# Weight loads cut into pieces between the transposing DMAs, an earlier first residual, and a shared expert in groups of 512 tokens

## What was changed

Each expert load is now three DMAs issued in three turns, one behind the two transposing DMAs of a turn: experts 2 and 3 in turns 0 to 5 (before: all six ahead of turn -2, the first that turns queries), experts 4 to 7 in turns 8 to 10 of layers 0 to 3, and the shared expert in turns 79 to 81. A layer's weights go in three pieces in turns 11 to 13 (before: stage and expert together behind the second-last turn of a layer). GpSimd's last EXPERT turns are unrolled, and the first four of eight accumulating DMAs are issued from turns 84, 86, 88 and 90 on. VectorE takes the first six statistics in turns 90 to 95. The shared expert works on 8 groups of 512 tokens: one chunk of 128 hidden columns for 512 tokens in each up step (12 matmuls of 512 columns and not 24 of 256), and the down products of a group come behind the up steps of the next one.

```diff
                     pair(h, PLAIN)
-                with eng.Fori(0, XPER // 2) as b:
-                    pair(eng.snap(b + start), LAST, eng.snap(b + (XALL - XPER) // 2))
+                if unroll == 0:
+                    with eng.Fori(0, XPER // 2) as b:
+                        pair(eng.snap(b + start), LAST, eng.snap(b + (XALL - XPER) // 2))
+                else:
+                    for t in range(ITEMS - AHEAD - XPER, ITEMS - AHEAD):
+                        one(t, t % 2, LAST, t + XALL - ITEMS + AHEAD)
+                        hook(t)
...
-                sp.dma_start(Wst[:, 0:WQKV].rearrange("p (k n) -> p k n", k=KH),
-                             w_qkv[l].rearrange("(k p) n -> p k n", p=P)).then_inc(s_wstage, 16)
-                sp.dma_start(Wst[:, WQKV:].rearrange("p (k n) -> p k n", k=KH),
-                             w_out[l].rearrange("(k p) n -> p k n", p=P)).then_inc(s_wstage, 16)
+                for k in range(KH):
+                    if part in (None, k):
+                        sp.dma_start(Wst[:, k * 3 * D:(k + 1) * 3 * D], w_qkv[l, k * P:(k + 1) * P, :]).then_inc(s_wstage, 16)
+                if part in (None, KH):
+                    sp.dma_start(Wst[:, WQKV:].rearrange("p (k n) -> p k n", k=KH),
+                                 w_out[l].rearrange("(k p) n -> p k n", p=P)).then_inc(s_wstage, 16)
...
-            for e in range(2, 4):
-                load_expert(e)
             stage_rows(1)
             for l in range(DEPTH):
                 first = NB * l
-                turns(first - 2, 0)
-                if l:
-                    install(l, 3)
-                turns(first - 1, 1)
-                if l == DEPTH - 1:
-                    for ready in (s_wq, s_wk, s_wv, s_wo):
-                        sp.wait_ge(ready, 32 * DEPTH)
-                    load_expert(E)
-                with sp.Fori(first // 2, (first + NB) // 2 - 2) as h:
-                    for p in range(2):
-                        turns(sp.snap(h * 2 + p), p)
-                turns(first + NB - 4, 0)
-                if l + 1 < DEPTH:
-                    for j in range(3):
-                        install(l + 1, j)
-                turns(first + NB - 3, 1)
-                if l + 2 < DEPTH:
-                    stage(l + 2)
-                    stage_rows(l + 2)
-                if l + 4 < E:
-                    sp.wait_ge(s_xlo, NB // 2 * l + XEARLY + 1)
-                    load_expert(l + 4)
+                for i in range(-2, NB - 2):
+                    turns(first + i, i % 2)
+                    if l and i == -2:
+                        install(l, 3)
+                    if l == DEPTH - 1 and -1 <= i < 2:
+                        if i == -1:
+                            for ready in (s_wq, s_wk, s_wv, s_wo):
+                                sp.wait_ge(ready, 32 * DEPTH)
+                        load_expert(E, i + 1)
+                    if l == 0 and 0 <= i < 6:
+                        load_expert(2 + i // 3, i % 3)
+                    if l + 4 < E and 8 <= i < 11:
+                        if i == 8:
+                            sp.wait_ge(s_xlo, NB // 2 * l + XEARLY)
+                        load_expert(l + 4, i - 8)
+                    if l + 2 < DEPTH and 11 <= i < 14:
+                        stage(l + 2, i - 11)
+                        if i == 13:
+                            stage_rows(l + 2)
+                    if l + 1 < DEPTH and i == NB - 4:
+                        for j in range(3):
+                            install(l + 1, j)
...
-            item_loop(pool, one, AHEAD, between={g - 7: partial(first_root, g) for g in range(1, 4)})
             h0v = h0_rows.rearrange("(t p) d -> p t d", p=P)
-            pool.wait_ge(s_h0st[3], 16)
 
             def add_h0(g):
 
                 pool.wait_ge(s_x, ITEMS + (GT // TB) * (g + 1))
                 x4 = slice(GT * g, GT * (g + 1))
                 pool.dma_start(X[:, x4, :], h0v[:, x4, :], accum_op=ALU.add).then_inc(s_h0add[g], 16)
+
+            def add_first():
+                pool.wait_ge(s_h0st[3], 16)
+                add_h0(0)
+
+            item_loop(pool, one, AHEAD, between={g - 7: partial(first_root, g) for g in range(1, 4)} |
+                      {ITEMS - 12: add_first} | {ITEMS - 12 + 2 * g: partial(add_h0, g) for g in range(1, 4)}, unroll=XPER)
 
             def root(g):
 
...
                                                 out_offset=bass.IndirectOffsetOnAxis(ap=sloti[:, g % ROWS, c, t:t + 1], axis=0))\
                             .then_inc(s_scat[g % ROWS], 16)
 
-            add_h0(0)
-            add_h0(1)
+            add_h0(4)
             root(0)
-            add_h0(2)
             root(1)
+            add_h0(5)
             low(0)
-            add_h0(3)
             root(2)
-            add_h0(4)
+            low(1)
             root(3)
-            low(1)
-            add_h0(5)
+            add_h0(6)
             root(4)
             low(2)
-            add_h0(6)
             add_h0(7)
             root(5)
             low(3)
...
-            def up_shared(i, half):
-                g, t0 = i // 2, 2 * (i % 2)
-                up(i, half, E, lambda b, k: xT[g % RING][:, t0:t0 + 2, b, k, :])
+            def up_shared(g, c):
+
+                n = HC * g + c
+                if n >= 2:
+                    pe.wait_ge(s_g, n - 1)
+                for w in range(2):
+                    n_ = 0
+                    for a, b in PARTS:
+                        for k in range(KH):
+                            last = mm(pb[2 * (c % 2) + w][:, :].rearrange("p (t n) -> p t n", t=GT),
+                                      cols(a, E, 2 * k + w, c * P, P),
+                                      xT[g % RING][:, :, b, k, :], start=(n_ == 0), stop=(n_ == 5))
+                            n_ += 1
+                last.then_inc(s_h12, 1)
+
+            def down_shared(i):
+
+                g = i // 2
+                pe.wait_ge(s_glo, HC * (g + 1))
+                if i >= 2:
+                    pe.wait_ge(s_acc, i - 1)
+                for w in range(2):
+                    n_ = 0
+                    at = (2 * (i % 2) + w) * P
+                    for a, b in PARTS:
+                        for c in range(HC):
+                            last = mm(pb[4 + i % 2][:, w * D:(w + 1) * D], gShl[:, a, c, at:at + P], cols(b, E, KH * 2 + c // 2, c % 2 * D, D),
+                                      start=(n_ == 0), stop=(n_ == 11))
+                            n_ += 1
+                last.then_inc(s_y, 1)
...
-            up_shared(1, 0)
+            up_shared(0, 2)
             ranks(0)
-            up_shared(1, 1)
-            down(0, 0, E)
+            up_shared(0, 3)
             ranks(1)
             gates_of(2)
             for g in range(1, NG):
-                up_shared(2 * g, 0)
-                down(2 * g - 1, 1, E)
-                up_shared(2 * g, 1)
+                up_shared(g, 0)
+                down_shared(2 * g - 2)
+                up_shared(g, 1)
+                down_shared(2 * g - 1)
                 if g + 1 < NG:
                     ranks(g + 1)
-                up_shared(2 * g + 1, 0)
-                down(2 * g, 0, E)
-                up_shared(2 * g + 1, 1)
+                up_shared(g, 2)
+                up_shared(g, 3)
                 if g + 2 < NG:
                     gates_of(g + 2)
...
-            gate(0, 0, 0)
+            silu_of(0, 0)
+            high_shared(0, 0)
             high(2)
             share_exp(0)
-            gate(0, 0, 1)
+            silu_of(1, 1)
+            high_shared(0, 1)
             share_exp(1)
             high(3)
-            gate(1, 1, 0)
-            gate(1, 1, 1)
+            silu_of(2, 0)
+            high_shared(0, 2)
+            silu_of(3, 1)
+            high_shared(0, 3)
             for g in range(1, NG):
                 if g + 1 < NG:
                     share_exp(g + 1)
-                gate(2 * g, 0, 0)
+                silu_of(HC * g, 0)
                 if g + 3 < NG:
                     high(g + 3)
-                gate(2 * g, 0, 1)
-                gate(2 * g + 1, 1, 0)
-                gate(2 * g + 1, 1, 1)
-
+                silu_of(HC * g + 1, 1)
+                for c in range(HC):
+                    if c >= 2:
+                        silu_of(HC * g + c, c % 2)
+                    high_shared(g, c)
...
-                                                **{ITEMS - 5 + g: partial(stats_of, g) for g in range(5)}})
+                                                **{ITEMS - 6 + g: partial(stats_of, g) for g in range(6)}})
...
-            gate(0, 0)
+            gate_shared(0, 0)
             choose(0)
-            gate(0, 1)
-            stats_of(5)
+            gate_shared(0, 1)
             choose(1)
             rank(0)
-            gate(1, 0)
-            share(0, 0)
-            gate(1, 1)
+            gate_shared(0, 2)
+            gate_shared(0, 3)
             rank(1)
             stats_of(6)
             stats_of(7)
```

(94 more changed lines are left out.)

## The program it belongs to

```python
h = jnp.take(W.T, ids, axis=0)                      # 4096 tokens x 256
a = layernorm(h)
for l in range(6):                                  # attention
    r = a
    q, k, v = split(layernorm(a, gamma[l], beta[l]) @ w_qkv[l], 3)
    q, k = softmax(q, axis=1), softmax(k, axis=2)   # over tokens, over channels
    ctx = einsum('bic,bjc->bij', k, v)
    a = einsum('bic,bij->bjc', q, ctx) @ w_out[l] + b_out[l] + r
h = h + a                                           # the first residual
x = layernorm(h)
w = softmax over the top 2 of x @ gate_w            # 8 experts, zero elsewhere
out = sum over experts of swiglu(x, ew1, ew2, ew3) * w
out = out + swiglu(x, sw1, sw2, sw3)                # shared expert, hidden 512
h = h + out
```

## Baseline

| what | value |
|---|---|
| median of 3 runs | 1507.23 us (1504.76 to 1515.43) |
| profiled execution, its own time | 1501.51 us |
| span of its trace | 1499.6 us |
| TensorE matmul busy | 1285.8 us (86%) |
| VectorE busy | 1044.8 us (70%) |
| GpSimd busy | 960.9 us (64%) |
| ScalarE busy | 832.4 us (56%) |
| DMA queue of SyncE and ScalarE (q1) | 117.99 MB, 34.6% of 16 engines |
| DMA queue of GpSimd (q0) | 25.32 MB, 9.6% of 16 engines |

### Profiler output for the unedited kernel

The page is one execution under the profiler, slowest core; times in us unless marked ns, Lnnn a source line. Parts: engine busy times, 40 slices in busy tenths (PEclk is TensorE's granted clock), DMA queues, the critical chain, the costliest instruction groups (busy, mean ns, idle before and its releaser), DMA issues. The chain is left out here.

```text
span 1499.6 us, 38135 instructions
## 1 busy us (share of the span) xinstructions
PE 1285.8 (86%) x11376; PEld 1098.1 (73%) x11377; DVE 1044.8 (70%) x2675; ACT 832.4 (56%) x2286; POOL 960.9 (64%) x958
## 2 busy tenths in 40 slices
PE   4401599989989998999899999887999999999996
PEld 4400488878878887888788888766887888888885
DVE  3245889978988897899789989766565444444443
ACT  2220487867867876878688777665542222232221
POOL 0067789879887987988788888647651343333333
PEclk8755799999999999999999999989999999999998
DMA  9993533443263336334533443685535444343340
GB/s 324 384 311 98 137 64 70 111 110 70 56 172 58 61 69 159 62 67 110 113 63 63 95 102 69 93 101 126 144 92 140 65 59 62 56 68 57 57 64 8
DMA packets 354320, 157.16 MB, mean 105 GB/s; under 512 B 283857, under 2 KB 338641, under 8 KB 354257
## 3 DMA queue, kind: packets, MB, share of 16 engines
q1 hardware_dynamic: 320994, 117.99, 34.6%
q0 software_dynamic: 20064, 25.32, 9.6%
q10 hardware_dynamic: 13200, 13.11, 2.5%
HBM read 44.50 MB, written 42.64 MB: 58 GB/s over the span
## 5 line engine op out<-in xcount | busy, mean ns | idle before, releaser
L722 PE MATMUL bank<-hT,Wc 128*128 128x256 f16 x2304 | 288.0, 276 | 86.9 <-DMA hT<-hhl 75.3
L722 PEld LDWEIGHTS bank<-hT,Wc 128*128 128x128 f16 x2304 | 227.8, 99 | 116.1 <-issue 87.4
L682 POOL DMA_INDIRECT out_rows<-h0b,payin x78 | 121.7, 1560 | 234.1 <-DVE h0b L1401 210.7
L819 PE MATMUL bank<-xTg,Wall 128*128 128x256 f16 x1872 | 210.9, 273 | 0.0
L819 PEld LDWEIGHTS bank<-xTg,Wall 128*128 x1872 | 183.2, 98 | 21.1
L588 POOL TENSOR_TENSOR h0b<-h0b,rows 128x512 f32<-128x512 f32 x96 | 121.7, 1268 | 118.5 <-DVE h0b L1185 67.1
L835 PE MATMUL bank<-Wall,gThl 128*128 (+1 forms) x1320 | 161.0, 277 | 22.9 <-DVE gThl L1348 22.9
L1060 ACT ACTIVATE silu<-bank 128x512 f32<-128x512 f32 x110 | 65.5, 596 | 206.2 <-PE bank L819 206.1
L1342 DVE SCALAR_TENSOR_TENSOR gT<-bank,silu 128x512 f32<-128x512 f32 x110 | 76.0, 691 | 144.6 <-ACT silu L1060 144.4
L835 PEld LDWEIGHTS bank<-Wall,gThl 128*128 128x128 f16 x1320 | 125.6, 98 | 56.9 <-issue 27.0
L722 PE MATMUL bank<-Wc,MT 128*128 128x256 f16 x1152 | 144.9, 277 | 12.7 <-DVE MT L1207 12.7
(11 more groups left out here) (146 smaller groups left out, 2588.9 us busy)
## 6 DMA issues: line engine op xcount, KB each, us to landing
Wall<-in_L_tok_W SPq DMA_DIRECT2D x25, 512.0 KB, 7.8
emb_rows<-Wall ACTq DMA_DIRECT2D x25, 512.0 KB, 11.4
Wall<-in_L_ffn_ew SPq DMA_DIRECT2D x24, 512.0 KB, 8.1
Wc<-Wn SPq DMA_DIRECT2D x48, 128.0 KB, 2.2
Wst<-in_L_attn_w_qkv SPq DMA_DIRECT2D x6, 768.0 KB, 4.7
h_rows<-Wall SPq DMA_DIRECT2D x4, 1024.0 KB, 4.8
X<-h_rows POOLq DMA_DIRECT2D x8, 512.0 KB, 7.6
out_rows<-X SPq DMA_DIRECT2D x8, 512.0 KB, 3.2
```

The source lines that it names most:

```text
L682: pool.indirect_dma_start(out=out_rows, out_offset=bass.IndirectOffsetOnAxis(ap=got(j % PAYS, w, 0, i32), axis=0), in_=yout[j % 2][:, w, : ...
L722: last = mm(to, lhs(a, k, o), moving, start=(i == 0 and k == 0), stop=(i == 2 and k == 1))
L819: last = mm(to, cols(a, e, 2 * k + w, (2 * half + c) * P, P), moving, start=(n_ == 0), stop=(n_ == 5))
```

## Measured

The kernel now needs 2.4% less time.

The changed kernel takes 1471.06 us (median of 10 runs, 1468.09 to 1473.61), the kernel before 1507.1 us in the same comparison: a ratio of 0.976, with a 95% interval of 0.974 to 0.978. TensorE is busy for 1275.3 us (87%) and not 1285.8 us.

The account below looks back on a forecast made before the run. It took attention turns to be bound by TensorE wherever its operands arrive. Gains of 22 + 7 + 5 + 6 + 4 = 44 us, less 4 us for pieces that delay a turn, gave 1467 us, range 1448 to 1488 us.

Parts of the forecast that it names:

- 7 us at the start of attention: First turn of queries, stretch at 160 us: 10 us missing, 7 saved as experts 2 and 3 no longer stand ahead.
- the 4 us taken off: Deducted from the 44 us sum of gains, for load pieces that delay a turn after all.
- The four pauses: Attention dips, once per layer in four layers, about 7 us each; pieces save 6 us a dip as mean, 22 us.
- a layer's weights (the stage) and an expert in the queue: Attention dips come where a stage and an expert stand ahead of the transposing DMAs; four layers have both.
- 5 us for the accumulating DMA of the embedding: End of attention: the 7.28 us DMA on the chain of waits, issued at turn 84, is off it; 5 us gained.
- 6 us for waits on turned rows in the shared expert: Start of shared expert: four transfers gone, so the 5.87 us wait and others like it shrink by 6 us.
- 4 us for the shared expert in groups of 512 tokens: Same matmul columns; only waits like 1.26 us ahead of down products go, about 1 us in each of four groups.

## Review

### Why the prediction was near in its sum and off in most of its terms

The main cause of the gain is that the weight loads no longer stand together ahead of the transposing DMAs. With the loads alone put back as they were, in place and form, the changed kernel took 1496.3 us and not 1471.1: 25 us of the 36 us gained. With the same loads but the three small row vectors taken out of the group it took 1475.3 us. In the traces each of four layers had one item that came about 14.1 us behind the last, where it now comes 8.3 us behind: with the loads put back, ScalarE waited 5.0 us for the late transposing DMA of the softmaxed queries, and TensorE 4.9 us for ScalarE.

The prediction of 1467 us was 4 us off, inside its range, and its chance of 0.90 for faster by over 1% was borne out by 2.4%. That the sum is so near is in part luck: 12.7 us of what was forecast did not come (7 us at the start of attention, 5.7 us at its end), while two other terms brought 8 us more than forecast and the 4 us taken off were mostly not needed. Term by term:

- **The four pauses, one in each of four layers, 22 us forecast: right.** Measured 24.5 us from the first item to item 80 in the traces, and 25 us on the chip. It was read from missing matmuls in stretches of 20 us, where a pause and the slow clock behind it both count.
- **That it takes a layer's weights (the stage) and an expert in the queue: half the story.** Stage and expert together, 2.5 MB, behind one turn earlier in the layer cost 2 to 4 us in all. With a further 0.77 MB behind them they cost 15 us more. At the end of a layer, taking out only the three row vectors, 0.38 MB, removed 21 of the 25 us. The transposing DMAs have a lead; the group of 2.9 MB overran it, and 2.5 MB hardly did. Cutting the loads was not needed: with every load whole but in different turns the kernel took 1470.3 us.
- **7 us at the start of attention: missed, nothing came.** The step was to take the 74 matmuls in the stretch of 20 us at 160 us, half of a full one, for a wait on the loads of experts 2 and 3. The loads have left that place, and the stretch holds 72; with all loads put back the first item started 0.8 us earlier, not later. VectorE's timeline after shows the reason; the same work stood in the trace before, under 1 us earlier:

```profile
153.59 7.49 DVE L1206 TENSOR_SCALAR X<-Wall,mv,rstd 128x256 f32<-128x256 f32 x8
161.00 0.68 DVE L1267 TENSOR_REDUCE qmax<-bank 128x2 f32<-128x512 f32 x1
...
172.47 6.49 DVE L1206 TENSOR_SCALAR X<-Wall,mv,rstd 128x256 f32<-128x256 f32 x8
```

  VectorE normalises eight tiles for later items, in 7.49 us, ahead of the row maximum that the first softmax needs. TensorE waits 11.1 us for that softmax (11.6 before), until 163.8 us. A second such normalisation, of 6.49 us, stands ahead of the output weights of the first item (MT), for which TensorE waits 5.9 us (6.1 before); that is most of what the stretch lacks. No DMA stands in either chain.
- **5 us for the accumulating DMA of the embedding, taken off the chain by issuing it earlier, and 6 us for waits on turned rows in the shared expert: mis-sized.** With the early add alone undone the kernel lost 5.3 us for both together. Item 93 did gain 5.8 us, but the four adds slowed items 86 to 92 by 3.8 us, as transposing DMAs beside them landed after up to 6.2 us and not 3.1, and ScalarE waited for them 3.3 us and not 0.4. The transfer left the chain and came back as contention. The two waits for turned rows ahead of the gates fell from 9.1 to 7.0 us. The Trainium skill says in "DMA: Bandwidth & Descriptors", section "Issuing engines are not separate DMA queues", that DMAs of ScalarE, SyncE and GpSimd run on the same 16 DMA engines and interleave; the trace agrees, as the adds are GpSimd's and the transposing DMAs SyncE's.
- **4 us for the shared expert in groups of 512 tokens, from the waits ahead of its down products: too little.** With the groups alone undone the median rose by 8.7 us. Between the first gates and the first routed pair its slowest execution took 155 us, more than the 151.5 us before the change, and 145.5 us with the groups. The forecast read one wait of 1.26 us and took 1 us for each of four. Before the change these waits summed to 6.9 us; with the other parts of the change and no groups they were 11.6 us, two of them 3.5 and 3.9 us, and the groups leave 3.4 us. That they grew because the rows come early is not shown. The groups gave some back, 5.54 us in one wait behind the routing tables.
- **4 us off for pieces that delay a turn: at most 2 us came.** The third item of four layers takes 0.5 us longer than before (8.6 us and not 8.1), for a cause that is open. From the fourth item of a layer on, each item up to item 85 takes as long as before, to 0.1 us, also those with a piece in front of their transposing DMAs.

### What to carry to other kernels

Here a latency-bound DMA in a queue with bulk loads had a lead, and a group of loads was nearly free up to that lead and dear beyond it. In such a queue, add up all that stands ahead of it, the small broadcast rows too, and move the part that tips it, before cutting anything. Find the lead by adding a load that computes nothing, not by the average DMA share. Before a slow ramp is put down to the loads issued in it, read what each engine in the chain does there, in order.

### What the runs showed of the hardware

- The issue itself of a transposing DMA takes 1.23 us on SyncE's queue, but that of eqT took 2.6 to 4.7 us in the second layer with 2.5 to 3.3 MB of loads issued in the turn ahead of it. It also took 3.8 us beside GpSimd's accumulating DMAs, with no load on SyncE's queue.
- Three row vectors of 1 KB, each broadcast to 128 partitions (0.38 MB), delayed ScalarE by 3.7 us, more than a DRAM-to-DRAM copy of 0.77 MB did at another place of the layer (2.5 us).
- In an overfull group, two DMAs of 384 KB cost 7 us more over the kernel than one of 768 KB with the same bytes, 1503.2 and 1496.3 us; the cause is open.
- After an idle time of 4.9 us TensorE's granted clock was 0.57 in the next 4 us, and that stretch held 17 matmuls, not 39: part of what the pause cost came after it.
